# Layer 1 casts in the attention, input tiles normalised a step earlier, value and key weights in halves

**Trace summary.** One profiled execution on the slowest core, in us unless ns is written; L12 is line 12 of the kernel. 1 busy time (PEld: TensorE's weight loads), 2 busy tenths in 40 slices (PEclk: granted clock), 3 DMA queues, 4 the chain that ended last, 5 costly groups with the idle time before them and its releaser, 6 DMA issues.

```text
span 2793.1 us, 40392 instructions; the slowest of 8 cores (2746.5 to 2793.1 us)
## 1 busy us (share of the span) xinstructions
PE 2530.1 (91%) x12460; PEld 1172.9 (42%) x12704; DVE 1456.6 (52%) x3409; ACT 881.8 (32%) x1230; POOL 1011.7 (36%) x684
## 2 busy tenths in 40 slices
PE   5889989989999777988898889888899999999998
PEld 2444434444444333433343334344444444444443
DVE  3144434454456543655475645555467666764443
ACT  2333333321112332243224422344225424432420
POOL 0011111110015552566356642111057755744432
PEclk9999999999999988998999999999999999999999
DMA  9175565327944996367737874783445544643432
GB/s 197 39 170 124 97 138 122 91 91 195 252 174 153 178 183 199 138 160 192 190 138 172 201 191 155 219 205 122 161 151 188 192 179 154 200 164 138 147 124 76
DMA packets 127506, 443.97 MB, mean 159 GB/s; under 512 B 11872, under 2 KB 13920, under 8 KB 127296
## 3 DMA queue, kind: packets, MB, share of 16 engines
q1 hardware_dynamic: 99648, 386.84, 42.1%
q0 software_dynamic: 27648, 54.53, 15.0%
HBM read 397.03 MB, written 134.48 MB: 190 GB/s over the span
## 4 chain that ended last, share of the span: by engine, by line
PE 71%; DMA 12%; DVE 7%; issue 5%; ACT 3%; POOL 1%; DVEq 0%; another core or an unknown queue 0%; SPq 0%; ACTq 0%; POOLq 0%
PE PS L489 24%; PE PS L572 20%; PE PS L524 10%; DMA A<-s_gu 8%; PE PS L410 3%; PE PS L389 3%; PE PS L434 3%; PE PS L377 3%; PE PS L367 1%; DVE BNS L765 1%; PE PS L455 1%; DVE BNS L762 1%; ACT A L1136 1%; DMA A<-xa 1%; ACT A L1140 1%
## 5 line engine op out<-in xcount | busy, mean ns | idle before, releaser
L489 PE MATMUL PS<-A 128*128 128x512 bf16 x3948 | 915.7, 391 | 117.4 <-DMA A<-s_gu 91.0
L572 PE MATMUL PS<-A 128*128 128x512 bf16 x3009 | 665.1, 379 | 3.7 <-issue 0.5
L489 PEld LDWEIGHTS PS<-A 128*128 128x128 bf16 x4032 | 400.9, 100 | 630.3 <-issue 190.4
L572 PEld LDWEIGHTS PS<-A 128*128 128x128 bf16 x3072 | 299.6, 98 | 357.0 <-issue 2.3
L1467 POOL TENSOR_TENSOR A<-A 128x1024 f32<-128x1024 f32 x64 | 150.6, 2353 | 541.9 <-DVE A L1016 541.9
L524 PE MATMUL PS<-A 128*128 128x512 bf16 x1495 | 335.1, 379 | 4.2 <-issue 1.4
L1408 POOL TENSOR_TENSOR A<-A 128x512 bf16<-128x512 f32 x144 | 182.8, 1270 | 405.9 <-DVE A L937 405.4
L1140 ACT ACTIVATE A<-PS 128x512 bf16<-128x512 f32 (+5 forms) x246 | 174.9, 727 | 344.3 <-PE PS L377 135.5
L1390 POOL TENSOR_TENSOR A<-A 128x1024 f32<-128x1024 f32 x32 | 75.2, 2351 | 545.8 <-ACT A L1182 545.8
L980 DVE SCALAR_TENSOR_TENSOR A<-PS,A 128x512 f32<-128x512 f32 x144 | 99.4, 690 | 280.4 <-PE PS L489 259.5
L524 PEld LDWEIGHTS PS<-A 128*128 128x128 bf16 x1536 | 147.3, 98 | 178.5 <-issue 7.1
(11 more groups left out here) (121 smaller groups left out, 2619.0 us busy)
## 6 DMA issues: line engine op xcount, KB each, us to landing
A<-s_gu SPq DMA_DIRECT2D x144, 896.0 KB, 6.2
A<-x_in SPq DMA_DIRECT2D x64, 512.0 KB, 12.4
A<-xa SPq DMA_DIRECT2D x64, 512.0 KB, 7.7
A<-xc SPq DMA_DIRECT2D x64, 512.0 KB, 6.8
s_gu<-A SPq DMA_DIRECT2D x48, 640.0 KB, 4.7
s_gu<-gu POOLq DMA_DIRECT2D x48, 512.0 KB, 15.0
A<-s_gu SPq DMA_DIRECT2D x96, 256.0 KB, 6.1
xa<-A SPq DMA_DIRECT2D x32, 512.0 KB, 5.2
```

Of the source, the lines that this page charges most:

```text
L489: ins = pe.matmul(b, A[:, w + cc * 128:w + (cc + 1) * 128], A[:, x + cc * 512:x + (cc + 1) * 512], start=(fresh and cc == 0), stop=(cc == ...
L572: ins = pe.matmul(b, A[:, H0 + hc * 1024 + t * 128: H0 + hc * 1024 + (t + 1) * 128], A[:, WD0 + hc * 1024 + dh * 512: WD0 + hc * 1024 + (d ...
```

**Old kernel.**

| view | value |
|---|---|
| median of 3 runs | 2779.51 us |
| profiled execution, its time | 2794.65 us |
| its span, slowest core | 2793.1 us |
| spans of the 8 cores | 2746.5 to 2793.1 us |
| TensorE busy | 2530.1 us, 91% |
| VectorE, ScalarE, GpSimd busy | 52%, 32%, 36% |
| chain that ended last | TensorE 71%, DMA 12%, VectorE 7%, ScalarE 3% |
| its largest DMA share | s_gu into SBUF, 8% |
| DMA moved | 443.97 MB, 159 GB/s in the mean |

**Task.**

```python
def _layernorm(x, axis=-1, eps=1e-5):
    m = jnp.mean(x, axis=axis, keepdims=True)
    v = jnp.var(x, axis=axis, keepdims=True)
    return (x - m) / jnp.sqrt(v + eps)

def _L0_attn_ref(x, Wq, Wk, Wv):          # causal, one head of 1024
    q = jnp.einsum('btc,dc->btd', x, Wq)
    k = jnp.einsum('btc,dc->btd', x, Wk)
    v = jnp.einsum('btc,dc->btd', x, Wv)
    qk = jnp.einsum('btd,bsd->bts', q, k) * 1024 ** (-0.5)
    qk = jnp.where(causal, qk, -jnp.inf)
    return jnp.einsum('bts,bsd->btd', jax.nn.softmax(qk, axis=-1), v)

def _ffn_ref(x, w_gate, w_up, w_down):    # int32 weights, hidden 3072
    gate = jnp.einsum('bsd,hd->bsh', x, w_gate / 127.0)
    up = jnp.einsum('bsd,hd->bsh', x, w_up / 127.0)
    return jnp.einsum('bsh,dh->bsd', silu(gate) * up, w_down / 127.0)

x = x + _layernorm(_L0_attn_ref(_layernorm(x), Wq, Wk, Wv))
x = x + _layernorm(_ffn_ref(_layernorm(x), *L0_ffn))
x = x + _layernorm(_L1_attn_ref(_layernorm(x), *L1_attn))   # windowed: only the last 32 rows of a sequence need its products
x = x + _layernorm(_ffn_ref(_layernorm(x), *L1_ffn))
```

**Change tried.** The casts of layer 1's gate and up weights (24 DMAs) and of its attention weights (5 DMAs) are issued by GpSimd in the attention's steps, between those of layer 0, and no longer in passes 1 to 3. The input tile that steps ahead of its use is normalised in step n - 6 and no longer in step n - 5; the first tiles of the feed-forward part follow it by one step. The value weights and the key weights are loaded in two column halves with a semaphore each, and GpSimd issues its weight loads once the first two input tiles have landed; the value products and the weight product run over all tiles of the first half and then of the second.

```diff
@@ -439,25 +439,26 @@
             def attention():
                 for t in range(4):
                     x_tile(t)
-                pe.wait_ge(S["wv_in"], 16)
-                for t in range(4):
-                    values(t)
+                for dh in range(2):
+                    pe.wait_ge(S["wv_in%d" % dh], 16)
+                    for t in range(4):
+                        values(t, (dh,))
                 for t in range(4, 8):
                     x_tile(t)
                 for t in range(4, 8):
                     values(t)
                 pe.wait_ge(S["wq_in"], 16)
-                pe.wait_ge(S["wk_in"], 16)
-                for cc in range(8):
-                    for hf in range(2):
+                for hf in range(2):
+                    pe.wait_ge(S["wk_in%d" % hf], 16)
+                    for cc in range(8):
                         b = work(("M", cc, hf))
                         for dd in range(8):
                             ins = pe.matmul(bank(b), A[:, WQ0 + dd * 1024 + cc * 128: WQ0 + dd * 1024 + (cc + 1) * 128],
                                             A[:, WK0 + dd * 1024 + hf * 512: WK0 + dd * 1024 + (hf + 1) * 512],
                                             start=(dd == 0), stop=(dd == 7))
                         fill(("M", cc, hf), ins)
...
-                for hf in range(2):
-                    wait_free(pe, ("M", 7, hf))
+                for cc in (6, 7):
+                    wait_free(pe, ("M", cc, 1))
                 queries(0, range(8))
                 for n in range(32):
                     if n:
...
@@ -465,9 +466,9 @@
                     scores(n)
                     if 4 <= n < 28:
                         x_tile(n + 4)
-                    if n >= 28:
-                        x_tile(32 + 2 * (n - 28))
-                        x_tile(33 + 2 * (n - 28))
+                    if 27 <= n < 31:
+                        x_tile(32 + 2 * (n - 27))
+                        x_tile(33 + 2 * (n - 27))
                     if n:
                         weighted(n - 1)
                     if 5 <= n < 29:
...
-                    us = (n + 5,) if 3 <= n < 27 else (32 + 2 * (n - 27), 33 + 2 * (n - 27)) if 27 <= n < 31 else ()
+                    if 27 <= n < 31:
+                        x_evac(32 + 2 * (n - 27))
+                        x_evac(33 + 2 * (n - 27))
+                    us = (n + 6,) if 2 <= n < 26 else (32 + 2 * (n - 26), 33 + 2 * (n - 26)) if 26 <= n < 30 else ()
                     if us:
                         x_stats(us)
...
-                    if t < 2:
-                        normalise(t + 4)
+                for dh in range(2):
+                    for t in range(4):
+                        values(t, (dh,))
+                        if dh == 0 and t < 2:
+                            normalise(t + 4)
                 normalise(6)
                 normalise(7)
                 for t in range(4, 8):
                     values(t)
...
+                    us = (n + 6,) if 2 <= n < 26 else (32 + 2 * (n - 26), 33 + 2 * (n - 26)) if 26 <= n < 30 else ()
                     for u in us:
                         normalise(u)
...
@@ -1379,22 +1381,24 @@
                 po.tensor_tensor(out=a21, in0=a21, in1=a11, op=ALU.subtract).then_inc(S["xsum"], 1)
 
             def attention():
-                for dst, src, sem in ((WV0, wvt0, "wv_in"), (WQ0, wq0, "wq_in"), (WK0, wk0, "wk_in")):
-                    po.dma_start(out=A[:, dst:dst + 8192].rearrange("p (c d) -> p c d", d=1024),
-                                 in_=src.rearrange("(c p) d -> p c d", p=128)).then_inc(S[sem], 16)
+                for i in range(2):
+                    po.wait_ge(S["x_in%d" % i], 16)
+                for dst, src, sem, lo, hi in ((WV0, wvt0, "wv_in0", 0, 512), (WV0, wvt0, "wv_in1", 512, 1024),
+                                              (WQ0, wq0, "wq_in", 0, 1024),
+                                              (WK0, wk0, "wk_in0", 0, 512), (WK0, wk0, "wk_in1", 512, 1024)):
+                    po.dma_start(out=A[:, dst:dst + 8192].rearrange("p (c d) -> p c d", d=1024)[:, :, lo:hi],
+                                 in_=src.rearrange("(c p) d -> p c d", p=128)[:, :, lo:hi]).then_inc(S[sem], 16)
                 for n in range(32):
                     if n < 24 and n % 2 == 0:
                         cast_raw(0, n // 2)
+                    if n % 6 == 5:
+                        po.dma_start(out=s_l1w[n // 6][:, :], in_=l1w[n // 6][:, :], max_dma_last_dim=4096
+                                     ).then_inc(S["cast_w"], 16)
+                    if n < 24 and n % 2:
+                        cast_raw(1, n // 2)
                     po.wait_ge(S["xr_in%d" % (n % 4)], 16 * (n // 4 + 1))
                     po.wait_ge(S["o_apply"], n + 1)
                     po.tensor_tensor(out=XR(n), in0=Y(n), in1=XR(n), op=ALU.add).then_inc(S["xadd"], 1)
-
-            def layer1_casts(B, g):
-                if B == 1 and g % 4 == 3 and g < 20:
-                    po.dma_start(out=s_l1w[g // 4][:, :], in_=l1w[g // 4][:, :], max_dma_last_dim=4096
-                                 ).then_inc(S["cast_w"], 16)
-                if B in (2, 3) and g % 4 == 3:
-                    cast_raw(1, 6 * (B - 2) + g // 4)
 
             def down_weights(l, q):
                 po.dma_start(out=A[:, WD0 + q * 6144:WD0 + (q + 1) * 6144].rearrange("p (c d) -> p c d", d=1024),
@@ -1455,7 +1459,6 @@
                     if g:
                         hidden(B, g - 1)
                     chain_gamma(B, g)
-                    layer1_casts(B, g)
 
             def down(B):
                 if B in FACTORED:
...
@@ -1554,10 +1557,10 @@
                 for n in range(32):
                     if n + 9 < 32:
                         x_load(n + 9)
-                    if 24 <= n < 28:
-                        sp.wait_ge(S["xst"], n + 5)
-                        xf_load(n - 24)
-                    if n == 28:
+                    if 23 <= n < 27:
+                        sp.wait_ge(S["xst"], n + 6)
+                        xf_load(n - 23)
+                    if n == 27:
                         for dc in (6, 7):
```

More of the change, by code:

```diff
@@ L241, in build_program @@
             + ["h0", "xsum", "xadd", "radd", "c_gam", "c_bet", "c_add", "t_w2k"]
-            + ["consts", "wv_in", "wq_in", "wk_in", "cast_w", "gb_in", "mi_in", "wo_in0", "wo_in1", "wo_in2",
+            + ["consts", "wv_in0", "wv_in1", "wq_in", "wk_in0", "wk_in1", "cast_w", "gb_in", "mi_in", "wo_in0", "wo_in1", "wo_in2",
                "wraw0", "wraw1", "wout0", "wout1", "tx_in",
@@ L369, in x_tile, with values @@
                 fill(("X", u), ins)
-            def values(t):
-                for dh in range(2):
+            def values(t, dhs=(0, 1)):
+                for dh in dhs:
                     b = work(("V", t, dh))
@@ L875, in attention @@
                         x_evac(n + 4)
-                    if 28 <= n < 32:
-                        x_evac(32 + 2 * (n - 28))
-                        x_evac(33 + 2 * (n - 28))
-                    us = (n + 5,) if 3 <= n < 27 else (32 + 2 * (n - 27), 33 + 2 * (n - 27)) if 27 <= n < 31 else ()
+                    if 27 <= n < 31:
+                        x_evac(32 + 2 * (n - 27))
+                        x_evac(33 + 2 * (n - 27))
+                    us = (n + 6,) if 2 <= n < 26 else (32 + 2 * (n - 26), 33 + 2 * (n - 26)) if 26 <= n < 30 else ()
                     if us:
```

**Forecast.** TensorE was taken to bound the kernel, losing time only where it waits or its clock falls. The terms -91 - 41 - 10 - 3 + 15 = -130 us gave 2650 us, range 2615 to 2700 us.

**Effect.** The kernel now needs 3.4% less time.

The changed kernel takes 2688.23 us against 2782.19 us for the kernel before, timed with it, in medians of 6 runs. The ratio is 0.9655, with a 95% interval of 0.9633 to 0.9677: faster, by some 96 us.

The account below looks back on a forecast made before the run.

Parts of the forecast that it names:

- 91 us of TensorE's waiting: Layer 0's three factored gate-and-up passes: taking the casts out gives back all of the product's wait for s_gu, 91 us.
- 41 us of slow clock: Factored passes' product: busy 915.7 us, against 875 us for six undisturbed passes, so 41 us more comes back.
- The term of 132 us: Factored passes: the 91 us of waiting for s_gu and the 41 us of slower clock, both to come back.
- 10 us from normalising input tiles a step earlier: Attention: of the 26 us waited for normalised tiles besides the start, 10 us counted as saved.
- 3 us from the split weights: Attention: split weights save at most the 5.3 us wait for wk; 3 us counted.
- a cost of 15 us: Attention: with the moved casts DMA engines come near full in short steps, input tiles land later; 15 us charged.
- The 13 us of gain: Attention: 10 us from normalising input tiles earlier and 3 us from the split weights.
- The way to the slower side: Attention: casts outrun the queue, GpSimd held, residual adds late, layer 0's raw weights not ready; 2800 us, slower given 0.02.
- 177 us of the 16 engines: Attention: the moved casts write 23 MB, taking about 177 us of the 16 DMA engines; room overall at share 0.58.

**Why the prediction was right in the passes and wrong in the attention.**

The main cause of the measured outcome is the removal of layer 1's casts from passes 1 to 3. With the casts alone moved, and all else as before, the ratio to the kernel before was 0.9613; with all of the change but the casts it was 0.995. The kernel came out some 96 us faster, and 130 us had been forecast; the measured 2688 us lie inside the range of 2615 to 2700 us because that range was wide enough for two errors of about 20 us each.

- **The passes stop waiting for weights.** The prediction took 91 us of TensorE's waiting for the weight chunks from s_gu and 41 us of slow clock from the trace, and said that both would come back. Both did: on the profiled cores the wait fell from 91.0 to 2.7 us, and the busy time of the product in the factored passes from 915.7 to 876.1 us, against 875 us forecast. In the passes where TensorE stood waiting between products the mean granted clock was 0.91 and 0.94, between the levels of 1.2 and 2.4 GHz; without these waits it was 1.00, the level of 2.4 GHz. The Trainium skill's page "TensorE: Matmul & The Clock Gate", section "Loop structure matters more than you think", has it that a long wait for a DMA between matmuls lets the array go cold; the trace agrees, with 165.04 us for 658 matmuls beside the waits and 145.22 us without.
- **The size was read from the slowest core.** That core waited 91.0 us; the 8 cores of the same execution waited 67.2 to 91.0 us, 74 us in the median, and the execution's 2794.65 us lay above the median of 2779.51 us. From pass 0's first product to the end a core gained 114 us in the median, and the profiled cores 134 us. The term of 132 us was about 18 us too large for a typical core. This is a size, not a mechanism.
- **The attention was to come out even, and lost 23 us.** Forecast were gains of 10 us from normalising input tiles a step earlier and 3 us from the split weights, and a cost of 15 us for tiles that land late beside the casts. That cost was put down as a charge of its own, independent of the earlier normalising. This step failed. As a measure, take the start of pass 0's first product in the median of the cores. The casts alone moved it from 626 to 629 us; the other two parts alone moved it to 614 us; both together moved it to 649 us, 32 us more than the two added up.
- **What stood in its place.** The earlier normalising left some loads too little time. With the DMA engines about half busy, as before (50% between 100 and 630 us), they land in time or nearly so; with the casts beside them (86%) a tile of the input takes 18.5 us to land instead of 12.4 us. The longest wait shows it: the load of a feed-forward tile was issued one step earlier together with its normalising, but the long step with query products that used to lie between the two now comes after both: 22.9 us from issue to use became 1.8 us. VectorE stood 16.4 us over this tile, and in its program the statistics of the attention output come behind. The loads of the attention's own input tiles were left in their old step and so lost a whole one. In all VectorE waited 35 to 41 us a core for input tiles, against 1 to 4 us before. With the loads also issued one step earlier the waits fell to 9 to 13 us, pass 0 started at 620 us, and the ratio was 0.9588, beside 0.9685 for the change itself on the same chip, 27 us apart. The tiles did not land faster in that run. With five of the 29 casts moved out of the attention instead, the waits fell to 4 to 10 us, so less DMA work helps too; but pass 0 paid over 60 us for it, and the ratio was 0.9805.
- **The 13 us of gain came, but not from where they were counted.** Without the casts the other parts gained 12 us. TensorE's wait for the key weights went as forecast, 5.3 us before and 0.8 us after the change. In the medians of the cores the first score product came 7.5 us sooner, ahead of any tile that is normalised a step earlier, and the 32 steps took 4.3 us less. So the weights, their order and their later loads brought more than the 3 us and the earlier normalising less than the 10 us, and that the sum was close is partly luck. The division is rough: with the casts alone moved, an edit that leaves the stretch up to that first product as it was, it still came 2.7 us sooner.
- **The way to the slower side did not come.** The prediction's way to a slower kernel had GpSimd held at its issues by a full queue. A cast of 512 KB took 60.4 us to land after the change and 15.0 us before, yet its issue took 0.56 and 0.57 us in the median. SyncE issued the load of the first of layer 0's raw weights 0.5 us after the store ahead of it in its order, so it did not wait for their casts.

The prediction's estimate of the DMA work was near: 177 us of the 16 engines for the moved casts. The share of the software queue between 100 and 630 us, which the casts use, rose from 18.9% to 56.1%, 197 us. What it left out was how early each load had been issued. The Trainium skill says in "DMA: Bandwidth & Descriptors", section "Issuing engines are not separate DMA queues", that DMAs issued by different engines run on the same 16 DMA engines and interleave. The trace agrees: beside that rise the input tiles, loaded on SyncE's queue, took 19.3 instead of 12.9 us to land there.

**What to carry to other kernels.**

When a consumer is moved ahead, look at the time between the issue of its load and its use, not at the count of steps: a load left in place loses a step, and one that moves along can still lose the long stretch of work that lay between. It is missed as soon as other traffic makes the loads slow. Here issuing the loads one step earlier was worth 27 us. Two parts of a change that act on the same wait can't be summed one by one: ask what each does with the other in place. And take a wait's size from all the cores, not from the slowest core of one execution, before it goes into a sum.

**What was not expected of the hardware.**

The same bytes cost very different time by where their transfer falls. Five casts of 2 MB each, issued in the second half of pass 0, made it 62 us longer (316 against 254 us), where VectorE waited 53.8 us for stores and 36.4 us for tiles; all 29 casts in the attention made it 2.5 us longer as long as the normalising stayed where it was. A queue four times slower to land (60.4 against 15.0 us a cast) did not hold back the engine that issues to it.
